# A streaming softmax in two parts: columns split 5 + 3 blocks in place of 4 + 4

## What was changed

The two parts become blocks 0 to 4 and blocks 5 to 7 (`HK = 5`). An exponential of the first part covers 2560 columns, one of the second 1536. The eight exponentials of the first part are given out three, three and two over blocks 5, 6 and 7, behind the copies of tiles 1, 4 and 6 (where there is no image v: 2, 4 and 7); before, they were two in each of blocks 4 to 7, behind tiles 1 and 5. The maxima of a part and the second scaling of g follow `HK`, so both stand at the end of block 4 and not of block 3.

```diff
-    HK = K // 2
-    HN = HK * NB
+    HK = 5
+    PART = ((0, HK), (HK, K))
+    EACH = 3
...
-                cols = scores[:, j, h * HN:(h + 1) * HN]
+                cols = scores[:, j, PART[h][0] * NB:PART[h][1] * NB]
...
                         if b is not None:
-                            if k >= HK and j in ((4,) if v is None else (1, 5)):
-                                exp_half(b, 0, 2 * (k - HK) + (j == 5))
+                            at = (2, 4, J - 1) if v is None else (1, 4, 6)
+                            if k >= HK and j in at and EACH * (k - HK) + at.index(j) < J:
+                                exp_half(b, 0, EACH * (k - HK) + at.index(j))
...
-                    if v is None and k >= HK:
-                        exp_half(b, 0, 2 * (k - HK) + 1)
...
-                wait(dve, f_stored, tile(b, (h + 1) * HK, 0))
+                wait(dve, f_stored, tile(b, PART[h][1], 0))
...
-                nc.vector.tensor_reduce(neg_max[:, h, :], block_max[:, :, h * HK:(h + 1) * HK], AX.X, ALU.max,
+                nc.vector.tensor_reduce(neg_max[:, h, :], block_max[:, :, PART[h][0]:PART[h][1]], AX.X, ALU.max,
```

## The computation

```python
g_x     = maxpool2(conv1x1(x, g_w, g_b)).reshape(b, inter, -1).transpose(0, 2, 1)
theta_x = conv1x1(x, theta_w, theta_b).reshape(b, inter, -1).transpose(0, 2, 1)
phi_x   = maxpool2(conv1x1(x, phi_w, phi_b)).reshape(b, inter, -1)
f       = jnp.einsum('bni,bis->bns', theta_x, phi_x)      # 4096 x 1024 an image
f_div_C = jax.nn.softmax(f, axis=1)                       # over the 4096 positions
y       = jnp.einsum('bns,bsi->bni', f_div_C, g_x)
y       = y.transpose(0, 2, 1).reshape(b, inter, h, w)
wy      = conv1x1(y, W_w, W_b)                            # then batch norm over the batch
return normalised(wy) * bn_gamma + bn_beta + x
```

## The kernel as it stood

| | |
|---|---|
| time, median of 3 runs | 2549.93 us (2548.34 to 2550.95) |
| profiled execution: time / span | 2549.83 us / 2548.0 us |
| TensorE matmul busy | 2342.7 us (92%) |
| VectorE busy | 1960.6 us (77%) |
| ScalarE busy | 1731.7 us (68%) |
| GpSimd busy | 1096.1 us (43%) |
| granted TensorE clock, mean | 0.968 |
| chain that ended last: TensorE / ScalarE | 74% / 2% |
| exponentials of 128 x 2048, 256 of them | 511.6 us |

### Profiler output for the unedited kernel

The page is one execution under the profiler, slowest core; times in us unless marked ns, Lnnn a source line. Parts: engine busy times, 40 slices in busy tenths (PEclk is TensorE's granted clock), DMA queues, the critical chain, the costliest instruction groups (busy, mean ns, idle before and its releaser), DMA issues.

```text
span 2548.0 us, 40110 instructions
## 1 busy us (share of the span) xinstructions
PE 2342.7 (92%) x10378; PEld 1882.5 (74%) x10378; DVE 1960.6 (77%) x4065; ACT 1731.7 (68%) x2709; POOL 1096.1 (43%) x804
## 2 busy tenths in 40 slices
PE   8999999999999999999999999999999978666665
PEld 6788787878787878787878787878888766444444
DVE  6887879787878888887878787879797966755555
ACT  2767686868686868676767677776767686654554
POOL 3455554545455555555555554545555520000000
PEclk9999999999999999999999999999999989987777
DMA  4212121222212121303030313131212127899998
GB/s 134 87 59 83 63 83 67 74 70 66 79 57 92 42 99 43 106 29 116 33 111 34 113 35 107 42 107 38 93 56 82 50 83 260 325 411 404 417 418 364
DMA packets 135640, 320.64 MB, mean 126 GB/s; under 512 B 13280, under 2 KB 13920, under 8 KB 135520
## 3 DMA queue, kind: packets, MB, share of 16 engines
q1 hardware_dynamic: 95840, 218.80, 24.8%
q10 hardware_dynamic: 39680, 100.68, 10.1%
HBM read 193.60 MB, written 125.83 MB: 125 GB/s over the span
## 4 chain that ended last, share of the span: by engine, by line
PE 74%; SPq 10%; DVE 7%; issue 3%; DMA 2%; ACT 2%; DVEq 1%; ACTq 1%; POOL 0%
PE f_ps L494 12%; PE f_ps L496 12%; PE f_ps L495 12%; PE ty_ps L494 11%; PE ty_ps L496 11%; PE ty_ps L495 11%; SPq L446 6%; SPq L444 3%; DVE scores L983 2%; PE cov_ps L581 2%; DVE gn_lo L1039 2%; PE cov_ps L591 2%; DVE scores L1215 1%; DMA scores<-y_dram 1%; ACT scores L694 1%
## 5 line engine op out<-in xcount | busy, mean ns | idle before, releaser
L1254 POOL TENSOR_TENSOR ring_lo<-scores,ring_hi 128x512 fp32r<-128x512 f32 x480 | 669.5, 1397 | 622.4 <-ACT ring_hi L706 622.4
L983 DVE TENSOR_SCALAR_CACHE_REDUCE scores<-f_ps 128x512 f32<-128x512 f32 x1024 | 675.6, 682 | 86.5 <-PE f_ps L496 77.5
L706 ACT ACTIVATE ring_hi<-scores 128x512 fp32r<-128x512 f32 x960 | 571.4, 623 | 244.2 <-PE ty_ps L496 231.8
L990 DVE TENSOR_TENSOR ring_lo<-scores,ring_hi 128x512 fp32r<-128x512 f32 x480 | 474.1, 988 | 94.6 <-ACT ring_hi L706 92.8
L694 ACT ACTIVATE scores<-scores,neg_max 128x2048 f32<-128x2048 f32 x256 | 511.6, 1999 | 20.4 <-DVE neg_max L1002 11.6
L494 PE MATMUL ty_ps<-ring_hi,gn_lo 128*128 128x512 f32 x1004 | 408.4, 407 | 35.2 <-DVE gT L967 20.6
L494 PE MATMUL f_ps<-th_hi,phi_lo 128*128 128x512 f32 x1024 | 406.7, 397 | 6.4 <-DVE scores L983 4.7
L495 PE MATMUL f_ps<-th_lo,phi_hi 128*128 128x512 f32 x1024 | 400.0, 391 | 0.0
L496 PE MATMUL f_ps<-th_hi,phi_hi 128*128 128x512 f32 x1024 | 399.4, 390 | 0.0
L495 PE MATMUL ty_ps<-ring_lo,gn_hi 128*128 128x512 f32 x1004 | 393.2, 392 | 0.0
L496 PE MATMUL ty_ps<-ring_hi,gn_hi 128*128 128x512 f32 x1004 | 393.0, 391 | 0.0
(11 more groups left out here) (145 smaller groups left out, 3854.0 us busy)
## 6 DMA issues: line engine op xcount, KB each, us to landing
scores<-x_dram SPq DMA_DIRECT2D x126, 512.0 KB, 21.2
out_dram<-scores ACTq DMA_DIRECT2D x126, 512.0 KB, 8.2
x_raw<-x_dram SPq DMA_DIRECT2D x97, 512.0 KB, 3.7
y_dram<-y ACTq DMA_DIRECT2D x128, 256.0 KB, 2.0
scores<-y_dram SPq DMA_DIRECT2D x62, 512.0 KB, 23.1
y_dram<-th SPq DMA_DIRECT2D x96, 256.0 KB, 2.1
th<-y_dram SPq DMA_DIRECT2D x96, 256.0 KB, 2.8
x_raw<-x_dram SPq DMA_DIRECT2D x64, 256.0 KB, 3.0
```

The lines of the kernel that those rows point to most:

```text
L706: nc.scalar.activation(ring_hi[:, slot(j), :], exp_tile(k, j), ACT.Identity).then_inc(p_hi_made, 1)
L983: nc.vector.tensor_scalar(exp_tile(k, j), f_ps[:, j % 4, :], 1.0, None, ALU.mult, ALU.max, accum_out=block_max[:, j, k:k + 1]).then_inc(f_ ...
L990: nc.vector.tensor_tensor(ring_lo[:, slot(j), :], exp_tile(k, j), f32(ring_hi[:, slot(j), :]), ALU.subtract).then_inc(p_lo_dve, 1)
L1254: nc.gpsimd.tensor_tensor(ring_lo[:, slot(j), :], exp_tile(k, j), f32(ring_hi[:, slot(j), :]), ALU.subtract).then_inc(p_lo_pool, 1)
```

## Expected

TensorE sets the pace, but ScalarE exceeds it in blocks 5 and 6: 1.9 + 1.9 + 1.0 - 0.5 = 4.3 us an image, 64 us over fifteen; 2549.9 + 64 = 2614, stated as 2610 us, between 2575 and 2645.

## On the chip

The edit cost 2.3% of the run time.

| | before | changed |
|---|---|---|
| time, median | 2550.1 us | 2609.2 us |
| ratio | | 1.0233, 95% interval 1.0215 to 1.0251 |
| profiled span | 2548.0 us | 2608.9 us |
| mean granted TensorE clock | 0.968 | 0.970 |

The change costs 59 us. (The kernel before has a median of 2549.93 us over three executions, of 2550.1 over four and of 2549.5 over the thirteen that stand beside the experiments.) The page of the changed kernel: the engines' busy time, the chain that ended last, and the first matmul of each attention product with the idle time ahead of it. In the line of the chain, "issue" is time in which an engine waited for nothing that the profile shows, and a q behind an engine's name is its sequencer.

The account below looks back on a forecast made before the run.

Parts of the forecast that it names:

- blocks 5 and 6: Steady stage, three exponentials each: ScalarE needs 12.9 us against TensorE's 11.0, so 1.9 us more per block.
- block 7: Steady stage: ScalarE 10.4 us at most, but the second exponential stands ahead of the last tile's copy; 1 us more.
- the giving back: The 0.5 us an image subtracted in the sum; the projections were said to give back only a few tenths.
- the 15 images: Images that run the steady stage with both halves: 4.3 us more each, 64 us together.
- the start: Where image 0 has scores alone: loses perhaps 2 us.
- the last image: Its bare second part wins about as much as the start loses, perhaps 2 us.
- The lengths of the blocks: Steady stage: TensorE about 11.0 us a block; ScalarE 12.9 us in blocks 5 and 6 after the change.
- The exponentials: On ScalarE, at about 0.90 ns a column: 2.46 us for 2560 columns and 1.54 us for 1536.
- Block 4: Steady stage: loses its two exponentials but gives no time back, since TensorE is full there.
- the projections: Give nothing back save a few tenths of a us, though their exponentials shrink by 3.7 us.
- The way to the other side: Copies' two-tile lead and lighter block 4 absorb blocks 5 and 6's surplus, projection gaps close: 2535 us; faster given 0.07.

## Afterwards

### Why the prediction was right, and which of its steps were off

**The main cause.** TensorE stands idle ahead of attention products because ScalarE has more work than TensorE in the two blocks that take three exponentials. ScalarE makes the high part of every probability tile in order with the exponentials. With three exponentials of 2.42 us it needs 13.88 us for a block, TensorE needs 11.88 us, and the block took 13.88 us. Blocks 5 and 6 grew by 3.93 us an image in this way, and block 7, with two exponentials, by 0.97 because one of them stands ahead of the block's last copy. Two runs show that it is the sum of ScalarE's time and neither the split of the softmax nor the number of instructions: the same kernel with these exponentials cut to 1536 of their 2560 columns, the rest left out, took 2544.3 us, and with the split of five and three kept, but two full exponentials a block and the last two put into the projections, 2544.05 us, against 2609.2 for the change and 2549.5 for the kernel before.

**The size.** Forecast were 4.3 us an image and 2610 us; measured were 4.17 us and 2609.2. By place: blocks 5 and 6 were forecast at 1.9 us each and took 2.00 and 1.93 more; block 7 at 1.0 and took 0.97 more; the giving back at 0.5 and was 0.72 (0.38 + 0.26 + 0.08). That the total came within 1 us is luck in part: the terms added up to 2614 us, and the forecast was put at 2610 without a reason. In the profiled executions the 15 images took 62.9 us more (64 forecast), the start 2.0 more and the last image, up to its last copy of y, 3.9 less, 61.0 us together.

**The lengths of the blocks were wrong by about the same amount on both sides.** The prediction gave TensorE 11.0 us a block and ScalarE 12.9. Both are about a microsecond short: a block lasts 11.88 us from one copy of y to the next, and the changed one 13.88. The stretches of 11.0 us that were read held about seven of a block's eight probability copies, and busy time leaves out the 0.6 to 0.7 us in which ScalarE issues the store of y and waits for its own copy. The difference of the two, 2.0 us, came out since both terms came from the same stretch. Taken from the changed block that ScalarE fills: 13.88 less the 3.28 us that three of 2.42 take more than two of 1.99 leaves 10.6 us of ScalarE's work in an old block, so the room was 1.3 us, and 3.28 - 1.3 is the 2.0 that the block grew by.

**The exponentials.** They were put at 2.46 and 1.54 us from a straight line between a copy of 512 columns and an exponential of 2048; the trace has means of 2.42 and 1.57. Between 1536 and 2560 columns the slope is 0.83 ns a column and not 0.90. With it, 0.20 us of the copy's 0.62 and 0.29 us of the exponential's 2.00 are left as fixed cost, so a line through the two was too steep. The Trainium skill, "ScalarE: Activation LUTs", section "What ACT_TABLE_LOAD costs", has about 280 ns + 0.833 ns a column for an activation with a bias by pointer. That makes 2413 and 1560 ns here, and the trace's means in the steady part, 2423 and 1572 ns, agree within 12 ns. It also says that activations one behind another overlap by about 93 ns, and the trace agrees: an instruction that waits for nothing starts 0.09 us before the one ahead of it ends. The reading of the accumulator, 0.18 us, takes up just this overlap: the instruction behind it starts 2.42 us after the start of an exponential of 2.42 us, and not 2.33.

**Block 4.** That it gives nothing back was wrong. Blocks 3 and 4 became shorter by 0.38 and 0.26 us. This comes with the later seam between the parts (the place where g is scaled for the second part) and not with the exponentials that left block 4: with the parts of four and four blocks kept, but no exponential in block 4, blocks 3 and 4 took 12.20 and 12.32 us, as before. In one image of the kernel before, TensorE waited 0.31 us in block 4 for VectorE to store a score tile; with five and three blocks and two exponentials a block it has no wait behind the seam, and block 5 took 11.70 us, so it is not that ScalarE's surplus hides the wait. Why the later seam costs less is not shown. Of the projections half a microsecond was expected, and 0.08 came; in one image TensorE was busy 46.9 of 48.65 us in them, with block 0, before and 46.8 of 48.56 after.

**Block 7.** The step held in mechanism: the second exponential stood ahead of the last tile's copy, and that tile's product came late. Its size was an estimate without a working, and that it fits the 0.97 us is luck: with that exponential put behind the last copy, block 7 took 11.13 us in place of 12.84, and the kernel 2589.5 us. So the place of one exponential costs 1.7 us in the block, of which about 0.75 do not show in the 0.97, because TensorE had begun block 7 about that much ahead of the copy of y from which the block is counted. The projections took 0.4 us longer without this delay, so it is worth about 20 us of the 59, a third. The 40 us left are ScalarE's surplus in blocks 5 and 6, less what blocks 3 and 4 and the last image gave back.

**The ends.** The start lost 2.0 us, as said (the first copy of y at 139.05 in place of 137.02 us). The last image won more than the 2 us forecast: its second part's eight exponentials run with nothing beside them and each took 1.56 in place of 1.99 us, 3.4 us in all, and the stretch from the copy of y in block 7 of the last but one image to the first one of the last fell from 26.52 to 22.86 us.

**The way to the other side.** The rival was that the copies' lead of two tiles and the lighter block 4 swallow the surplus, for 2535 us. The lead is worth at most once what it holds. Cut at TensorE's first score tile of each block, block 5 of one image took 13.39 us, 0.5 less than ScalarE's 13.88, and block 6 took 13.76: half a microsecond was swallowed once, and in block 6 next to nothing was left of it.

### What to carry to other kernels

Work that can be placed freely belongs where its engine has room in that stage. An engine with 66% of the span busy set the pace of two blocks in eight here, since it had 1.3 us to spare in 11.88 and was given 3.3 more. The block's length is then the sum of that engine's own instructions, so it can be forecast from a start-to-start timeline of one whole period; cut the period at an instruction that comes once in it, not at round times. And keep a long instruction out of the place just ahead of the last short one that the next engine needs: moved behind that one copy, the same exponential cost 1.7 us less.

### What was not expected

How much a single block seems to cost depends on the engine at which it is cut. With the long exponential moved behind the last copy, block 7 took 11.13 us from ScalarE's copy of y to the next, less than the 11.88 of an undisturbed block, as if the surplus of block 6 had been paid back. At TensorE's own first product it took 11.98 us: in a block in ScalarE's pace the copy of y falls behind TensorE, which has begun the next block's scores 0.68 us before it. The sum over an image does not depend on the cut. The second thing is how little the chain that ended last tells of the cause: it gave GpSimd 34% and ScalarE 5%, though GpSimd was busy for about half of each of these blocks. With two exponentials a block and none of the loss it gave GpSimd 33%. What named the engine that was full was ScalarE's own timeline, 13.88 us without a wait for TensorE, beside GpSimd's waits for ScalarE's copies, 19.5 us in three blocks where they had been 13.7 before.
